# Context and state products on 32-column strips of TensorE, with three banks in turn and a new order in a block

## The chip, the cores and the metric

The kernel runs on one core of one Trainium2 chip. The metric is the device time of one execution in microseconds; lower is better. The profile is one execution taken by the hardware profiler, and its rows carry line numbers of the kernel before.

## The reference

One transformer layer on x of 8192 rows by 512 columns, all in float32. Six vectors (shift, scale and gate for each half) come from a small modulation product. Then:

```python
h = layernorm(x) * (1 + ca) + sa
qkv = h @ w_qkv.T + b_qkv                      # 16 heads of 32
q_prime, k_prime = elu(q) + 1.0, elu(k) + 1.0
kv_cumsum = cumsum(einsum('bhtd,bhte->bhtde', k_prime, v), axis=2)
context = einsum('bhtd,bhtde->bhte', q_prime, kv_cumsum)
norm = einsum('bhtd,bhtd->bht', q_prime, cumsum(k_prime, axis=2))
out = context / (norm[..., None] + EPS)
x = x + ga * (out @ w_out.T + b_out)
h = layernorm(x) * (1 + cb) + sb
x = x + gb * ((silu(h @ wg.T) * (h @ wu.T)) @ wd.T)   # hidden width 1536
```

The attention is linear: a row's context needs only the running sum of outer products of k' and v over the rows up to it, for each head.

## The kernel before, in words

The program is written engine by engine, and each engine's order is written out by hand; semaphores alone tie the engines together. An engine carries out its instructions in that order and stands at a wait until it is met, with all that follows behind it.

**Two phases.** Phase 1 does the attention half in 32 blocks of 256 rows, each of two chunks of 128. Phase 2 does the feed-forward half in 16 blocks of 512 rows. `phase1_blocks` (L278) calls each engine's `step` for block 0, then for 28 blocks in a loop of two blocks a pass (14 passes), and then for the last three. In step i the engines finish the attention of block i and at the same time project block i + 1 (`has_proj`) and turn the normalised x of block i + 2 (`has_x`).

**A float32 product by three.** Weights and activations of the projections are split in a high and a low part, and each product is three matmuls of one pass each. The attention products (scores, context, state) are float32 as they stand; TensorE does each in two passes, each a weight load and a multiply, so the trace counts two for one in the code.

**Attention of a chunk.** `scores` (L1034) multiplies k by q for each head: a head has 32 channels, so each product uses 32 rows of the array, and the four heads of a group write to banks 0 to 3. VectorE multiplies by the causal mask (`mask_scores`, L675). `from_state` (L1049) writes q times the running state into banks 0 and 1, and `context_matmul` (L1057) adds, for each of 16 heads, the masked scores times v: the masked scores of 128x128 are the stationary operand, and the 33 columns of v (32 and a column of ones that gives the norm) move. `add_to_state` (L1067) adds the chunk's k times v to the state: for each group of four heads the 128 channels of k are stationary, and 4 x 33 columns of v move, so that products of unlike heads arise too; VectorE masks them out (`mask_state`, L703) as it copies the state to SBUF for the next chunk.

**Banks.** PSUM has eight banks. 0 to 3 hold scores and context, 4 and 5 the state (`state_bank`, L178), 6 and 7 are a ring of two (`ring`, L179). All else goes through the ring: projections of q and k (`qk_matmul`, L1009, four groups of 24 matmuls of 256 columns), of v (`v_matmul`, L1018, two of 12 of 512 columns), the output projection (`out_matmul`, L1080, 12 of 512 columns a chunk), and the transposes of x, of k and of the context (`turn_x`, `turn_k`, `turn_ctx`).

**The order on TensorE** (`step`, L1125): turned context of the chunk before, scores of the first chunk, projection groups 0 and 1, `from_state`, context of the first chunk woven head by head with group 2, group 3, state, output projection of the chunk before, turned k, scores of the second chunk, v, turned context, `from_state`, turned k, context of the second chunk woven with the output projection of the first, state, turned x.

**ScalarE** reads the projections of q and k (`elu`), the turned k (`k_in`), the turned context (`ctx_split`) and the turned x (`turn_in`). **VectorE** adds the two parts of elu (`elu_sum`), masks, divides (`context`), adds the residual (`add_residual`), normalises and splits (`split_h`). **GpSimd** adds the bias to the residual; **SyncE** and GpSimd issue the DMAs. The change moves no DMA.

## Time and profile before

| | |
|---|---|
| median of 3 runs | 2384.27 us (2382.96 to 2390.19) |
| profiled execution | 2382.94 us |
| its span, first to last instruction | 2381.2 us |
| granted clock of TensorE, mean | 0.997 |
| instructions | 38881 |

In the profile PE is TensorE's multiply, PEld its weight load, which runs beside the multiplies; DVE is VectorE, ACT ScalarE, POOL GpSimd, SP SyncE. Multiplies are pipelined, so that the busy times of a row of them overlap; how fast they follow each other is read from their starts. In a timeline's row stand the start, the time from the first start to the last end, engine, line, operation, tiles, rows and columns of the stationary operand, shape of the result, and the number of instructions that are merged.

### The profile page before, as it was taken

The page shows a single profiled execution, that of the slowest core. Times are in us where ns is not written, and L with a number is a line of the kernel's source. Part 1 is how long each engine was busy: PE and PEld are TensorE (multiplying, and loading weights), DVE is VectorE, ACT ScalarE, POOL GpSimd, SP SyncE. Part 2 cuts the span into 40 slices and gives each one's busy share as a digit, 9 for nine tenths or more (in the row PEclk, how much of TensorE's full clock was granted, in tenths as well). Part 3 has the DMA queues.
Part 4 walks back from the last instruction along what each step waited for, and adds up shares of the span by engine and source line. Part 5 has one row for each costly group of instructions (what it writes and reads, how often), then busy time and mean ns, then how long its engine had stood idle before and what let it go on. Part 6 is the DMA issues. An engine that isn't in the chain of part 4 may idle for free.

```text
span 2381.2 us, 38881 instructions
## 1 busy us (share of the span) xinstructions
PE 2326.0 (98%) x15358; PEld 2045.9 (86%) x15358; DVE 1182.0 (50%) x2407; ACT 699.2 (29%) x1378; POOL 157.0 (7%) x180
## 2 busy tenths in 40 slices
PE   6999999999999999999999999999999999999998
PEld 5899999999989898989898888888888888888887
DVE  6655555555555555555555344344443444444443
ACT  5333333333323232323231222222222222222221
POOL 3100000000000000000010000000000000000000
PEclk9999999999999999999998999999999999999999
DMA  6211111111111111111114011111001111111000
GB/s 217 103 55 40 54 40 54 40 54 40 54 40 54 40 54 43 51 46 48 51 54 147 23 36 36 36 35 35 24 11 35 35 35 35 35 35 35 21 15 36
DMA packets 56487, 115.12 MB, mean 48 GB/s; under 512 B 4352, under 2 KB 4352, under 8 KB 56192
## 3 DMA queue, kind: packets, MB, share of 16 engines
q1 hardware_dynamic: 53840, 105.14, 13.2%
q0 software_dynamic: 2608, 9.44, 1.2%
q8 instruction: 27, 0.44, 0.1%
q14 instruction: 12, 0.10, 0.0%
HBM read 81.01 MB, written 33.56 MB: 48 GB/s over the span
## 4 chain that ended last, share of the span: by engine, by line
PE 95%; DVE 2%; ACT 1%; issue 1%; DMA 0%; SPq 0%; DVEq 0%; ACTq 0%
PE bank L1252 29%; PE bank L1013 17%; PE bank L1261 15%; PE bank L1082 9%; PE bank L1021 7%; PE bank L1062 6%; PE bank L1044 3%; PE bank L1054 2%; PE bank L1069 2%; PE bank L1077 1%; PE bank L1030 1%; PE bank L1240 1%; ACT hf L494 1%; PE bank L1002 1%; DMA stage_m<-in_wmod_t 0%
## 5 line engine op out<-in xcount | busy, mean ns | idle before, releaser
L936 DVE TENSOR_TENSOR hid<-bank,sil 128x512 f32<-128x512 f32 x192 | 132.8, 692 | 584.8 <-ACT sil L609 584.8
L1062 PEld LDWEIGHTS bank<-v_rows,masked 128*128 128x128 f32 x2048 | 335.7, 191 | 16.3
L609 ACT ACTIVATE sil<-bank 128x512 f32<-128x512 f32 x192 | 114.8, 598 | 775.3 <-PE bank L1252 775.3
L1013 PE MATMUL bank<-hh,wqkv_h 128*128 128x256 f32 x1024 | 315.4, 308 | 6.8 <-DVE hl L661 5.4
L1013 PE MATMUL bank<-hl,wqkv_h 128*128 128x256 f32 x1024 | 311.1, 304 | 0.0
L1062 PE MATMUL bank<-v_rows,masked 128*128 128x33 f32 x2048 | 303.6, 239 | 0.0
L1252 PE MATMUL bank<-g_h,wg 128*128 128x512 f32 x768 | 300.9, 392 | 0.0
L1261 PE MATMUL bank<-wd,hid_h 128*128 128x512 f32 x768 | 300.3, 391 | 0.2 <-DVE hid_l L941 0.2
L1252 PE MATMUL bank<-g_l,wg 128*128 128x512 f32 x768 | 299.3, 390 | 0.0
L1261 PE MATMUL bank<-wd,hid_l 128*128 128x512 f32 x768 | 299.0, 389 | 0.0
L1252 PE MATMUL bank<-g_l,wu 128*128 128x512 f32 x768 | 298.8, 389 | 0.0
L1252 PE MATMUL bank<-g_h,wu 128*128 128x512 f32 x768 | 298.8, 389 | 0.0
L1013 PE MATMUL bank<-hh,wqkv_l 128*128 128x256 f32 x1024 | 290.7, 284 | 0.0
L666 DVE TENSOR_TENSOR qk<-e_part,r_part 128x512 f32<-128x512 f32 x128 | 94.1, 736 | 243.3 <-ACT e_part L512 243.3
L1013 PEld LDWEIGHTS bank<-hh,wqkv_h 128*128 128x128 f32 x1024 | 197.6, 193 | 12.1 <-DVE hl L661 5.0
L505 ACT ACTIVATE e_part<-bank,neg_bqk_cols 128x256 f32<-128x256 f32 x256 | 107.5, 471 | 308.3 <-PE bank L1013 308.3
L1013 PEld LDWEIGHTS bank<-hh,wqkv_l 128*128 128x128 f32 x1024 | 197.9, 193 | 0.0
L1013 PEld LDWEIGHTS bank<-hl,wqkv_h 128*128 128x128 f32 x1024 | 197.8, 193 | 0.0
L678 DVE TENSOR_TENSOR masked<-bank,causal 128x512 f32<-128x512 f32 x256 | 158.5, 680 | 24.9 <-PE bank L1044 24.9
L1261 PEld LDWEIGHTS bank<-wd,hid_h 128*128 128x128 f32 x768 | 144.2, 188 | 30.1 <-DVE hid_l L941 0.6
L1252 PEld LDWEIGHTS bank<-g_h,wg 128*128 128x128 f32 x768 | 144.7, 188 | 29.6
L1252 PEld LDWEIGHTS bank<-g_h,wu 128*128 128x128 f32 x768 | 144.2, 188 | 30.0
(126 smaller groups left out, 3571.2 us busy)
## 6 DMA issues: line engine op xcount, KB each, us to landing
xb<-in_x SPq DMA_DIRECT2D x32, 512.0 KB, 4.0
xres<-in_x SPq DMA_DIRECT2D x64, 256.0 KB, 3.5
x_dram<-xres SPq DMA_DIRECT2D x64, 256.0 KB, 2.0
x1b<-x_dram SPq DMA_DIRECT2D x16, 1024.0 KB, 7.8
out_x<-y SPq DMA_DIRECT2D x15, 1024.0 KB, 5.1
piece<-in_w_ffn SPq DMA_DIRECT2D x32, 288.0 KB, 2.9
stage_m<-in_wmod_t SPq DMA_DIRECT2D x6, 1024.0 KB, 8.3
wg<-in_w_ffn POOLq DMA_DIRECT2D x1, 3072.0 KB, 10.7
```

The lines of the kernel that those rows point to most:

```text
L505: act.activation(e_part[:, g % 2, s], ring[b][:, s * TB:(s + 1) * TB], ACT.Relu, bias=neg_bqk_cols[:, s * KC + g:s * KC + g + 1], scale=-1.0)
L609: act.activation(sil[:, k % 2], bank[4 + 2 * (k % 2)][:], ACT.Silu, scale=W_SCALE)\
L666: dve.tensor_tensor(qk[:, parity, g], e_part[:, g % 2], r_part[:, g % 2], ALU.add)\
L678: dve.tensor_tensor(masked[:, :, j], bank[j][:, :].rearrange("p (g t) -> p g t", g=KC), causal[:].unsqueeze(1).broadcast_to((P, KC, CH)), ...
L936: dve.tensor_tensor(hid[:, k % 2], bank[5 + 2 * (k % 2)][:], sil[:, k % 2], ALU.mult)\
L1013: last = pe.matmul(ring[b][:, s * TB:(s + 1) * TB], ws[q][:, k, s * C + g * P:s * C + (g + 1) * P], hs[q][:, k], start=(r == 0), stop=(r = ...
L1021: last = pe.matmul(ring[b][:, :], hs[q][:, k, c * CH:(c + 1) * CH], ws[q][:, k, 2 * C:3 * C], start=(d == 0), stop=(d == 11))
L1044: last = pe.matmul(bank[j][:, g * CH:(g + 1) * CH], qk[rows, parity, g, 1, here], qk[rows, parity, g, 0, here], start=True, stop=True)
L1062: last = pe.matmul(bank[u][:, at_col:at_col + HV], masked[:, g, j], v_rows[:, parity, c, n * HV:(n + 1) * HV], start=False, stop=(n % (H / ...
L1082: last = pe.matmul(to_bank[:, :], (ctx_h, ctx_l, ctx_h)[q][:, c, k], (wout_h, wout_h, wout_l)[q][:, k], start=(d == 0), stop=(d == 11))
L1252: last = pe.matmul(bank[4 + 2 * (kf % 2) + s][:], w[:, k, kf * P:(kf + 1) * P], halves(g_hl[parity][half][:, k]), start=(k == 0 and half = ...
L1261: last = pe.matmul(bank[t][:], halves(hid_x[:, kf % 4, t * P:(t + 1) * P]), w_down[:, kf], start=(kf == 0 and half == 0), stop=(kf == KF - ...
```

## The change

**Strips.** The context of a head is now four matmuls instead of one: each takes 32 of the 128 columns of the masked scores as its stationary operand and writes to the 32 partitions of the result that belong to them. All four have the same 33 columns of v moving. The state update takes for each of the 16 heads its own 32 columns of k and 33 columns of v, so that only products of like heads arise, one below the other in a single bank; `spread_state` lays them out for `from_state`, with the same mask.

**Banks.** The state needs one bank now, and the ring has three: `bank_a`, `bank_b`, `bank_c` (6, 7, 5).

**Order.** The context of a chunk and its state update stand together, not woven with projections. The turned x stands ahead of the second chunk's `from_state`, the output projections stand alone, and ACT and DVE are written in the order in which TensorE now needs them.

```diff
-        state_bank = bank[4:6]
-        ring = bank[6:8]
+        state_bank = bank[4]
+        bank_a, bank_b, bank_c = bank[6], bank[7], bank[5]
...
             def step(i, half, parity, first, has_x, has_proj):
...
+                    k_in(i + 1, 0, bank_b, 1 - parity)
+                    ctx_split(2 * i, 0, bank_b)
...
                 if has_x:
                     turn_in(i + 2)
+                if has_proj:
+                    k_in(i + 1, 1, bank_b, 1 - parity)
...
-            def mask_state():
+            def spread_state():
+                rows = state_bank[:, 0:KC * HV].rearrange("p (g e) -> p g e", g=KC)
+                mask = head_mask[:].rearrange("p (j e) -> p j e", j=HG)
                 for u in range(2):
-                    last = dve.tensor_tensor(state[:, 2 * u:2 * u + 2],
-                                             state_bank[u][:, 0:2 * GV].rearrange("p (g e) -> p g e", g=2),
-                                             head_mask[:].unsqueeze(1).broadcast_to((P, 2, GV)), ALU.mult)
+                    g = slice(2 * u, 2 * u + 2)
+                    last = dve.tensor_tensor(state[:, g].rearrange("p g (j e) -> p g j e", j=HG),
+                                             rows[:, g].unsqueeze(2).broadcast_to((P, 2, HG, HV)),
+                                             mask.unsqueeze(1).broadcast_to((P, 2, HG, HV)), ALU.mult)
...
                 if has_proj:
-                    values(i + 1, 0, other, 1)
-                    values(i + 1, 1, other, 0)
-                ctx_low(2 * i, 0, ring[1])
...
+                    values(i + 1, 0, other, bank_c)
+                    values(i + 1, 1, other, bank_a)
+                    ctx_low(2 * i, 0, bank_b)
...
+                if has_x:
+                    split_h(i + 2)
                 context(2 * i + 1)
+                if has_proj:
+                    add_residual(2 * i, 0, bank_c)
+                    dve.wait_ge(state_done, 2 * i + 2)
+                    spread_state()
...
-                last = pe.matmul(bank[u][:, at_col:at_col + HV], masked[:, g, j], v_rows[:, parity, c, n * HV:(n + 1) * HV],
-                                 start=False, stop=(n % (H // 2) == H // 2 - 1), skip_group_check=True)
+                for t in range(CH // HD):
+                    rows = slice(HD * t, HD * (t + 1))
+                    last = pe.matmul(bank[u][rows, at_col:at_col + HV], masked[:, g, j, rows],
+                                     v_rows[:, parity, c, n * HV:(n + 1) * HV], start=False,
+                                     stop=(n % (H // 2) == H // 2 - 1), skip_group_check=True)
...
             def add_to_state(parity, c):
                 for g in range(KC):
-                    last = pe.matmul(state_bank[g // 2][:, (g % 2) * GV:(g % 2 + 1) * GV], k_rows[:, parity, c, g],
-                                     v_rows[:, parity, c, g * GV:(g + 1) * GV], start=False, stop=True,
-                                     skip_group_check=True)
+                    for j in range(HG):
+                        h = g * HG + j
+                        last = pe.matmul(state_bank[HD * j:HD * (j + 1), g * HV:(g + 1) * HV],
+                                         k_rows[:, parity, c, g, HD * j:HD * (j + 1)],
+                                         v_rows[:, parity, c, h * HV:(h + 1) * HV], start=False, stop=True,
+                                         skip_group_check=True)
                 last.then_inc(state_done, 1)
...
                 if has_proj:
...
                     if not first:
-                        pe.wait_ge(ctx_l_ready, 2 * i)
+                        pe.wait_ge(x1_ready, 2 * i - 1)
                     for d in range(24):
-                        qk_matmul(1, d, 0)
+                        qk_matmul(1, d)
...
+                add_to_state(parity, 0)
...
+                    for d in range(12):
+                        v_matmul(0, d, bank_c)
+                    if not first:
                         pe.wait_ge(x1_ready, 2 * i)
                     for d in range(12):
-                        v_matmul(0, d, 1)
+                        v_matmul(1, d, bank_a)
                     pe.wait_ge(k_rows_ready, 2 * n + 1)
...
+                if has_x:
+                    pe.wait_ge(xn_ready, 2 * i + 6)
+                    pe.wait_ge(v_ready, 2 * n + 1)
+                    turn_x(i + 2, 0)
+                    pe.wait_ge(v_ready, 2 * n + 2)
+                    turn_x(i + 2, 1)
 
                 from_state(2 * i + 1, parity, 1)
...
+                for h in range(H):
+                    context_matmul(2 * i + 1, parity, 1, h)
+                if has_proj:
+                    add_to_state(parity, 1)
+                pe.wait_ge(ctx_l_ready, 2 * i + 1)
...
+                    turn_k(n, 1, bank_b, other)
+                    if has_x:
+                        pe.wait_ge(hf_ready, 4 * n + 6)
+                    for d in range(12):
+                        out_matmul(0, d, bank_c)
```

How the order on TensorE moves, first at the first chunk's context, in the loop; before, from `from_state` on (a matmul of float32 counts once here; ISA and REGISTER_ALU set a wait's register):

```order
L1054 MATMUL bank<-state,qk 128x132 x4
L1154 REGISTER_ALU
L1062 MATMUL bank<-v_rows,masked 128x33
L1013 MATMUL bank<-hh,wqkv_h 128x256
L1062 MATMUL bank<-v_rows,masked 128x33
L1013 MATMUL bank<-hl,wqkv_h 128x256
L1013 MATMUL bank<-hh,wqkv_l 128x256
```

And the same place in the changed kernel:

```order
L1058 MATMUL bank<-state,qk 128x132 x4
L1068 MATMUL bank<-v_rows,masked 32x33 x64
L1078 MATMUL bank<-v_rows,k_rows 32x33 x16
L1168 REGISTER_ALU
L1017 MATMUL bank<-hh,wqkv_h 128x256
L1017 MATMUL bank<-hl,wqkv_h 128x256
```

The 16 products of 128 partitions among the projections became 64 of 32 partitions in one run, and the state update, which stood behind group 3, follows at once.

Then the second chunk, from the turned context on; before:

```order
L1077 MATMUL bank<-ident,ctx_rows 128x128 x4
L1051 ISA
L1054 MATMUL bank<-state,qk 128x132 x4
L1030 MATMUL bank<-ident,qk 128x128 x4
L1062 MATMUL bank<-v_rows,masked 128x33 x4
L1082 MATMUL bank<-wout_h,ctx_h 128x512
L1062 MATMUL bank<-v_rows,masked 128x33
L1082 MATMUL bank<-wout_h,ctx_l 128x512
```

In the changed kernel:

```order
L1087 MATMUL bank<-ident,ctx_rows 128x128 x4
L1198 REGISTER_ALU
L1006 MATMUL bank<-ident,xn 128x128 x8
L1055 ISA
L1058 MATMUL bank<-state,qk 128x132 x4
L1068 MATMUL bank<-v_rows,masked 32x33 x64
L1078 MATMUL bank<-v_rows,k_rows 32x33 x16
L1034 MATMUL bank<-ident,qk 128x128 x4
L1221 REGISTER_ALU
L1092 MATMUL bank<-wout_h,ctx_h 128x512
```

The turned x moved from the end of the block to ahead of `from_state`; the turned k and the output projection now stand behind the context and end the block.

## Rows read from the trace of the kernel before

**Rows 1.** Page, part 1: busy time of each engine, its share of the span.

```profile
PE 2326.0 (98%) x15358; PEld 2045.9 (86%) x15358; DVE 1182.0 (50%) x2407; ACT 699.2 (29%) x1378; POOL 157.0 (7%) x180
```

**Rows 2.** Page, part 4: the chain that ended last, shares of the span.

```profile
PE 95%; DVE 2%; ACT 1%; issue 1%; DMA 0%; SPq 0%; DVEq 0%; ACTq 0%
```

**Rows 3.** Table by stretches: to the loop's first pass, one block, phase 2.

```profile
core 0: us, PE busy (x) PEld busy (x) DVE busy (x) ACT busy (x) POOL busy (x), PEclk, DMA share, GB/s
30.00:165.00 135.00, 129.06 (x1074) 118.50 (x1073) 80.70 (x163) 58.17 (x130) 26.51 (x16) 1.00 0.28 97
598.70:638.10 39.40, 38.65 (x328) 35.75 (x328) 21.34 (x48) 13.07 (x29) 3.50 (x4) 1.00 0.14 47
1313.00:2380.00 1067.00, 1061.16 (x4802) 880.58 (x4800) 458.21 (x824) 258.12 (x441) 18.16 (x30) 1.00 0.09 31
```

**Rows 4.** Timeline of TensorE in one steady block, 600 to 637 us.

```profile
600.36 0.39 PE L1013 MATMUL bank<-hh,wqkv_h 128*128 128x256 f32 x1
...
606.22 1.06 PE L1054 MATMUL bank<-state,qk 128*128 128x132 f32 x8
607.12 0.30 PE L1062 MATMUL bank<-v_rows,masked 128*128 128x33 f32 x2
...
613.52 0.28 PE L1013 MATMUL bank<-hh,wqkv_h 128*128 128x256 f32 x1
...
616.40 1.06 PE L1069 MATMUL bank<-v_rows,k_rows 128*128 128x132 f32 x8
617.22 0.48 PE L1082 MATMUL bank<-wout_h,ctx_h 128*128 128x512 f32 x1
...
620.06 0.60 PE L1030 MATMUL bank<-ident,qk 128*128 128x128 f32 x4
620.59 1.17 PE L1044 MATMUL bank<-qk 32*128 32x128 f32 x32
621.69 0.50 PE L1021 MATMUL bank<-wqkv_h,hh 128*128 128x512 f32 x1
...
629.08 0.98 PE L1062 MATMUL bank<-v_rows,masked 128*128 128x33 f32 x8
...
635.33 1.15 PE L1069 MATMUL bank<-v_rows,k_rows 128*128 128x132 f32 x8
636.32 1.04 PE L1002 MATMUL bank<-ident,xn 128*128 128x128 f32 x8
```

**Rows 5.** Groups of weight loads by shape: busy, mean ns of one.

```profile
L1062 PEld LDWEIGHTS bank<-v_rows,masked 128*128 128x128 f32 x2048 | 335.7, 191 | 16.3
...
L1201 PEld LDWEIGHTS bank<-ones_row,w_held 128*1 128x1 f32 x2 | 0.1, 80 | 0.1
```

**Rows 6.** Timeline cut at 620.607, 620.715 (scores' loads), 629.10, 629.12 (a head's multiplies).

```profile
620.58 0.20 PEld L1044 LDWEIGHTS bank<-qk 32*128 32x128 f32 x4 [0.17 <-issue]
...
620.58 0.31 PEld L1044 LDWEIGHTS bank<-qk 32*128 32x128 f32 x8 [0.17 <-issue]
...
629.08 0.20 PE L1062 MATMUL bank<-v_rows,masked 128*128 128x33 f32 x1
...
629.08 0.31 PE L1062 MATMUL bank<-v_rows,masked 128*128 128x33 f32 x2
```

**Rows 7.** Waits of TensorE: the longest one, times, longest us.

```profile
PE bank L1077 <- ACT hf L494: 21.4, 30, 0.8
```

**Rows 8.** Timeline of VectorE at the end of that block.

```profile
636.00 0.23 DVE L688 TENSOR_SCALAR den<-bank 128x8 f32<-128x8 f32 x2
...
636.55 0.76 DVE L697 TENSOR_TENSOR ctx_rows<-bank,rden 128x256 f32<-128x256 f32 x2
...
639.54 0.69 DVE L661 TENSOR_TENSOR hl<-hf,hh 128x512 fp32r<-128x512 f32 x1
```

**Rows 9.** DMA queues: instruction packets at 30 to 165; queues at 165 to 1190.

```profile
q8 instruction: 9, 0.15, 0.4%
...
q1 hardware_dynamic: 25897, 48.77, 14.3%
```

More of the change, by code:

```diff
@@ L862, in step @@
                 piece_range(i)
-                if not has_proj:
+                if has_proj:
+                    elu_sum(i + 1, 1, other)
+                else:
                     weights_held()
+                context(2 * i)
+                dve.wait_ge(state_done, 2 * i + 1)
+                spread_state()
                 if has_proj:
                     elu_sum(i + 1, 2, other)
-                context(2 * i)
-                if has_proj:
                     elu_sum(i + 1, 3, other)
-                dve.wait_ge(state_done, 2 * i + 1)
-                mask_state()
                 if not first:
-                    add_residual(2 * i - 1, 1, ring[1])
+                    add_residual(2 * i - 1, 1, bank_a)
                 if not has_proj:
@@ L1001, in turn_x @@
                         k = 2 * u + q
-                        last = pe.transpose(banks[u][:, q * TB + t * P:q * TB + (t + 1) * P],
+                        last = pe.transpose((bank_c, bank_a)[u][:, q * TB + t * P:q * TB + (t + 1) * P],
                                             xn[:, t, k * P:(k + 1) * P], ident[:])
@@ L1087, in _ @@
             pe.wait_ge(consts_ready, 2)
-            for u in range(2):
-                last = pe.matmul(state_bank[u][:, 0:2 * GV], masked[:, 0, 0],
-                                 masked[:, 0].rearrange("p j t -> p (j t)")[:, 0:2 * GV], start=True, stop=True)
-            last.then_inc(state_zeroed, 1)
+            pe.matmul(state_bank[:, 0:KC * HV], masked[:, 0, 0],
+                      masked[:, 0].rearrange("p j t -> p (j t)")[:, 0:KC * HV], start=True, stop=True)\
+              .then_inc(state_zeroed, 1)
             pe.wait_ge(xn_ready, 2)
@@ L1126, in step @@
                 n, other = i + 1, 1 - parity
[L1127 removed]
+                if first:
+                    pe.wait_ge(v_ready, 2)
+                else:
                     if has_proj:
[L1129 removed]
+                        pe.wait_ge(hf_ready, 4 * n + 4)
                     else:
[L1131 to L1132 removed]
+                        pe.wait_ge(v_ready, 2 * i + 2)
+                    turn_ctx(2 * i - 1, bank_a)
                 scores(i, parity, 0)
[L1134 to L1140 removed]
+                pe.wait_ge(k_rows_ready, 2 * i + 2)
                 if has_proj:
[L1142 removed]
                     for d in range(24):
@@ L1165, in step @@
-                pe.wait_ge(k_rows_ready, 2 * i + 2)
-                add_to_state(parity, 0)
-                if has_proj and not first:
-                    pe.wait_ge(ctx_l_ready, 2 * i)
+                        qk_matmul(3, d)
+                    if not first:
+                        pe.wait_ge(ctx_l_ready, 2 * i)
+                        for d in range(12):
+                            out_matmul(1, d, bank_a)
                     pe.wait_ge(qk_read, 4 * n + 3)
-                    for d in range(12):
-                        out_matmul(1, d, ring[1])
@@ L1172, in step @@
-                if not has_proj:
+                    turn_k(n, 0, bank_b, other)
+                else:
                     turn_block0(1)
+                scores(i, parity, 1)
                 if has_proj:
                     pe.wait_ge(qk_read, 4 * n + 4)
-                    turn_k(n, 0, ring[0], other)
-                scores(i, parity, 1)
-                if has_proj:
-                    if first:
-                        pe.wait_ge(qk_read, 4 * n + 3)
-                    else:
+                    for d in range(12):
+                        v_matmul(0, d, bank_c)
+                    if not first:
@@ L1192, in step @@
[L1192 removed]
+                    pe.wait_ge(x1_ready, 2 * i - 1)
+                    turn_ctx(2 * i, bank_c)
+                if has_x:
[4 more added lines that the diff above has]
+                    turn_x(i + 2, 1)
                 from_state(2 * i + 1, parity, 1)
[L1195 to L1198 removed]
+                if not has_proj:
@@ L1204, in step @@
+                pe.wait_ge(ctx_l_ready, 2 * i + 1)
                 if first:
                     pe.wait_ge(wout_ready, 1)
-                for h in range(H):
-                    context_matmul(2 * i + 1, parity, 1, h)
-                    if h == 3:
-                        pe.wait_ge(ctx_l_ready, 2 * i + 1)
-                    if 3 <= h < 15:
-                        out_matmul(0, h - 3, ring[1])
-                    if h == 8 and not has_proj:
-                        turn_block0(3)
-                if has_proj:
-                    add_to_state(parity, 1)
@@ L1229, in turn_block0 @@
                 for t in range(NT):
-                    last = pe.transpose(ring[0][:, t * P:(t + 1) * P], x1n[:, t, k * P:(k + 1) * P], ident[:])
+                    last = pe.transpose(bank_b[:, t * P:(t + 1) * P], x1n[:, t, k * P:(k + 1) * P], ident[:])
                 last.then_inc(f_turned, 1)
```

130 lines of the change are left out of this document (52 added, 78 removed).

## Prediction

> **What bounds the kernel now.** I read the page first: TensorE works 98% of the span, VectorE 50%, ScalarE 29% [rows 1]. The chain of waits says the same in time that counts: 95% of what ended last is TensorE's own work, DVE and ACT together 3% [rows 2]. The table by stretches then separates the two phases [rows 3]. A steady block of the first phase (256 rows of x) lasts 39.4 us; TensorE is busy for 38.65 of it, VectorE for 21.34, ScalarE for 13.07. The second phase (1067 us) is not touched by the change. So a change can pay only by taking TensorE time out of the first phase, and VectorE has 18 us of room in each block.
>
> The timeline of TensorE over one block shows where that time is [rows 4]. From 600.36 to 606.22 stand 48 projection matmuls alone: 5.86 us, 0.122 us each. From 607.12 to 613.52 stand 24 more with the 16 heads' context products woven in: 6.40 us, so the context costs 6.40 - 24 x 0.122 = 3.47 us. The second chunk's context is woven with the output projection, 629.08 to 635.33, 6.25 us; the 12 output matmuls alone take 617.22 to 620.06, 2.84 us, so the context costs 3.41 us. Weaving hides nothing: a head is two passes, and 32 passes in 3.4 to 3.5 us are 0.107 to 0.109 us each. What sets this is the weight load. The load of 128 columns takes 191 ns from start to end, of one column 80 ns [rows 5]: 111 ns for 127 columns, 0.87 ns a column, so a load occupies TensorE's load path for 0.11 us while the multiply of 33 columns behind it needs 0.03 (a head's first multiply has started at 629.08, its second by 629.12 [rows 6]). The state updates take 616.40 to 617.22 and 635.33 to 636.32, 0.82 and 0.99 us [rows 4].
>
> **The sum, against the profiled execution (2382.9 us; its span is 2381.2, the median of the three runs 2384.3, so 1.3 goes on at the end).**
>
> 1. Removed: 3.47 + 3.41 + 0.82 + 0.99 = 8.69 us a block, 32 blocks, less one state update that the last block has not: **-277 us**.
>
> 2. Removed: the wait of the context's transpose for ScalarE's copy of the next x, 21.4 us in 30 times [rows 7]. The turned x is now issued ahead of the second chunk's context, and from_state, the strips, the turn of k and the output projection (0.9 + 1.6 + 0.4 + 2.8 us) stand between it and the transpose that waited. What is late next there is VectorE, which now splits h before it does the context of the second chunk: the split ended at 640.23 and the turned x [rows 4] at about 637.3, so 2.9 us; the context adds 636.00 to 637.31, 1.3 us [rows 8]: 4.2 against 5.7 us, so it is in time by 1.5. **-21 us**.
>
> 3. Added: the same products on strips. A head is now four matmuls of two passes, 128 pairs of load and multiply a chunk, the state update 32: 160 pairs a chunk, 10,208 in all. A load of 32 columns is 32 x 0.87 = 28 ns, the multiply 30. The trace has no column strip. The nearest rows are the scores, on row strips of 32: four loads have started by 620.61 and end 0.20 us after the first one's start, hardly more than one full load's 0.19, and eight end after 0.31 [rows 5, 6], so four strips load side by side and the next four follow 0.11 us later. If column strips do the same, four pairs go in 28 to 30 ns, 7 to 7.5 ns a pair; if they take turns, 28 to 34 (34 is 1.10 us by 32 pairs of scores, all included [rows 4]). I take 8, near the lower end, since a strip is an own part of the array in either direction and the only strips in this trace run side by side: **+82 us** (bounds +68 and +347).
>
> 4. Added: the way in and out of strips. Scores start at 620.59, 0.09 us after their four transposes at 0.11 us would let them, and end at 621.69: 1.10 us for eight groups of 0.11, 0.22 over [rows 4]. A burst of strips costs 0.31 us so, 64 bursts: **+20 us**.
>
> 5. Added: instructions. A pass of the loop (two blocks) issues 656 pairs now, twice 328 [rows 3]; with 480 more it is 1136. Between 30 and 165 us the kernel fetched 9 instruction packets of some 16 KB while TensorE did 1074 pairs (119 a packet), 0.4% of 16 engines in 135 us, 0.96 us a packet; in the 13 passes that follow it fetched none: the loop stayed where it was [rows 3, 9]. A loop 1.7 times as long may stay too (0), or be fetched anew in each of 14 passes, 10 packets of 0.96 us: 134 us if nothing hides them. Most packets hold 14 us of work and hide; the four bursts of a pass (160 pairs in 1.6 us) outrun theirs. I let each wait three quarters of a packet: 56 x 0.7 = **+40 us**.
>
> 6. Waits that the new order adds. The second projection group now waits until VectorE has added the residual of the first chunk; that add (0.7 us) needs an output projection that ends a transpose, scores and 24 projections (0.4 + 1.1 + 2.9 us) earlier. The first value projection waits for the last group to be read, with the output projection and scores between. The second turn of x waits for VectorE to take the second value product: 0.69 us, as for the other operations of 128x512 [rows 8], against two turns of 0.44, some 0.2 us late with the semaphore: **+6 us** (0 to 10). ScalarE and VectorE get the same operations in another order, the spreading of the state over the same 2 x 264 elements: nothing, under VectorE's 18 us of room, of which a block of 33 us still leaves 11. DMA issues on SP and POOL neither change nor move against each other.
>
> 2382.9 - 277 - 21 + 82 + 20 + 40 + 6 = 2233, with the 1.3 **2234 us, 6.3% faster**.
>
> Two rules of the Trainium skill speak against it. TensorEngine Tiling (Array Packing), section Instruction Overhead, gives every matmul about 60 cycles of overhead, warns against taking the factor from a dimension that is already small, and here the moving side is 33 columns; at 60 cycles of 2.4 GHz (an estimate, 25 ns a pair) item 3 would be 255 us and, with item 5 at 5, the whole 2372. The scores neither refute nor show it: 28 ns a pair on average, but four of them started almost together [rows 6]. The Trainium skill's Runtime: NRT & Kernel Launch, section Instruction fetch mechanics, gives TensorE a memory of 2048 instructions, refilled in blocks of 256: a pass has 1312 of load and multiply now and would have 2272, which no longer fits, so by that rule the loop is fetched anew; that 1312 stayed agrees [rows 9], and what 2272 do no row shows.
>
> **The rivals.**
>
> *In turn (slower).* Place: the strips' load path in TensorE. If the four column strips share the path that loads full tiles now, a pair costs its own 28 ns and more, 28 to 34. At 31 item 3 is 316 us; the instructions then keep up (item 5 falls to 5): 2382.9 - 277 - 21 + 316 + 20 + 5 + 6 + 1 = 2433. It decides from about 26 ns a pair, where the items cancel. For it: full loads here never overlap each other, and all four strips read the same 128 partitions, while row strips read 32 each. Against: loads cost by column, and row strips do overlap. Chance 0.14.
>
> *A floor for each pair (slower).* The four overlap, but TensorE's issue spends a fixed time on every pair, whatever its size: the scores' average, 0.11 us for four, is then a floor and not their load. At 28 ns item 3 is 286 us, in all 2403. For it: no stretch of this trace goes faster than 28 ns a pair. Against: loads of the scores start in fours within a few ns. The Trainium skill's overhead rule, above, has this form. Chance 0.08.
>
> *Half side by side.* Two of four overlap, so that a pair takes 16 ns: item 3 is 163 us, in all 2315. Chance 0.13.
>
> *Instructions bind.* The strips run at 8 ns, but each packet of a refetched loop is waited for, at 134 us: 2328. The Trainium skill's rule on the 2048 instructions is its condition. For it: nothing in a burst hides a packet. Against: 0.96 us is short beside 14. Chance 0.10.
>
> *Nothing moves (within 0.3%).* The price falls by accident on the point where gains and costs cancel, 25 to 27 ns. Chance 0.05. That the change does not do what it says I exclude: the order of the built program shows the strips.
>
> **How the numbers follow.** Forecast 0.50: 2234, its own range 2170 (7 ns, nothing for instructions) to 2300 (10 ns, 85 us for instructions). Faster by over 0.3% (about what a measurement of this kernel can tell from no change): 0.50 + 0.13 + 0.10 = 0.73. Slower by over 0.3%: 0.14 + 0.08 = 0.22. Same: 0.05. The range that holds 8 in 10 begins at 2170 and takes in the two middle rivals, the floor and the low end of *in turn*, to 2415; left out are its upper part and some below 2170.
>
> **What would show it.** In the profile after: the loads of the strip lines start in fours with some 30 ns between fours (in turn: 28 ns or more between single ones); from from_state's end to the state update's end 1.6 us (in turn 5); a block lasts 34 to 35 us; the wait of the context's transpose for ScalarE is gone; instruction packets appear between 165 us and the end of the loop, some 10 a pass, with TensorE idle for less than a microsecond beside each. The forecast is wrong if a burst takes over 3 us, if blocks wait for VectorE, or if idle time beside packets sums to over 100 us.

## The result and the profile after

The change makes the kernel faster: 2259.69 us median of four runs (2257.79 to 2267.78) against 2383.61 (2382.89 to 2390.19). The ratio is 0.9481, 95% interval 0.9452 to 0.951. The prediction was 2234 with a range of 2170 to 2415; it claimed 149 us, and 124 came. The profiled execution of the changed kernel took 2267.78 us (span 2266.1) and is the slowest of the four, 8 over the median: its granted clock is 0.985, that of the other three 0.987 or 0.988. So sums of idle time and clock read from this trace are set against 2267.78 and not against the median. Its first `from_state` starts at 61.55 us, against 55.00 in the kernel before.

The busy time of TensorE, from the page's first part, is now

```profile
PE 2173.0 (96%) x23012; PEld 1876.5 (83%) x23012; DVE 1188.7 (52%) x2407; ACT 698.4 (31%) x1378; POOL 159.4 (7%) x180
```

153 us less than in [rows 1], with 7654 more pairs; VectorE and ScalarE have the work they had. The timeline of TensorE around a context (compare [rows 4]) shows where it went:

```profile
565.11 1.06 PE L1058 MATMUL bank<-state,qk 128*128 128x132 f32 x8
566.11 1.28 PE L1068 MATMUL bank<-v_rows,masked 128*32 128x33 f32 x127
567.19 0.21 PE L1078 MATMUL bank<-v_rows,k_rows 128*32 128x33 f32 x2
567.21 0.19 PE L1068 MATMUL bank<-v_rows,masked 128*32 128x33 f32 x1
567.23 0.45 PE L1078 MATMUL bank<-v_rows,k_rows 128*32 128x33 f32 x30
567.60 0.39 PE L1017 MATMUL bank<-hh,wqkv_h 128*128 128x256 f32 x1
567.82 0.28 PE L1017 MATMUL bank<-hl,wqkv_h 128*128 128x256 f32 x1
```

The context of a chunk, 128 pairs, takes 566.11 to 567.19: 1.08 us, 8.4 ns a pair, where it took 3.4 to 3.5. The state update takes 0.41 where it took 0.82 to 0.99. The way in is 0.10 us (eight `from_state` pairs of 0.112 would let the strips start at 566.01), and the second projection stands 0.22 behind the first instead of 0.12.

What came in is in the waits of TensorE. "Issue" means that it waited for nothing that the profile shows:

```profile
PE bank L1048 <- issue: 22.4, 13, 2.1
PE bank L1087 <- issue: 15.6, 13, 1.6
PE bank L1078 <- issue: 13.3, 15, 1.1
```

The wait of [rows 7] for ScalarE is gone. In its place stand idle stretches in the scores (L1048), ahead of the context's transpose (L1087) and within the state update (L1078): 51 us, each about once a pass of the loop, 53 with a smaller one. The timeline shows the first two next to each other, right behind the loop's backward jump, since `turn_ctx` at L1087 is the first work of a pass. The last line is the instruction queue in 588 to 592.2 us:

```profile
590.39 0.40 PE L1092 MATMUL bank<-wout_l,ctx_h 128*128 128x512 f32 x1
592.12 0.65 PE L1087 MATMUL bank<-ident,ctx_rows 128*128 128x128 f32 x4 [1.33 <-issue]
592.71 0.95 PE L1048 MATMUL bank<-qk 32*128 32x128 f32 x24
595.64 0.81 PE L1048 MATMUL bank<-qk 32*128 32x128 f32 x8 [1.99 <-issue]
596.38 0.58 PE L1017 MATMUL bank<-hh,wqkv_h 128*128 128x256 f32 x1
...
q8 instruction: 1, 0.02, 2.7%
```

That these are waits for code can be seen in the trace: each of the 39 stretches between 165 and 1190 us ends 1.1 to 2.0 us behind the end of an instruction packet, while packets come some 7 us apart. The one ahead of the context's transpose here ends 1.8 us behind a packet of 1.8 us (2.7% of 16 engines in 4.2 us) that started at 588.5.

The table by stretches (PEclk is the granted clock, 1.00 for 2.4 GHz and 0.50 for 1.2) shows what follows them:

```profile
592.00:594.00 2.00, 1.53 (x28) 1.27 (x29) 0.75 (x2) 0.60 (x1) 0.00 (x0) 1.00 0.62 192
594.00:596.00 2.00, 0.36 (x5) 0.36 (x7) 0.14 (x1) 0.00 (x0) 0.00 (x0) 0.90 0.54 167
596.00:598.00 2.00, 2.00 (x15) 1.77 (x11) 1.74 (x3) 0.00 (x0) 0.00 (x0) 0.50 0.77 272
598.00:600.00 2.00, 2.00 (x15) 2.00 (x14) 0.74 (x2) 0.00 (x0) 0.24 (x1) 0.74 0.16 56
```

Behind the jump TensorE runs some 3 us at 1.2 GHz, on projections that need the full clock. The mean granted clock is 0.985, where it was 0.997. A mean of 0.985 over 2266.1 us is 2 x 0.015 x 2266 = 68 us at half clock, against 14 before; half of that is lost, so 27 us more than before. Some 7 of the 68 lie in the first 62 us (granted clock 0.94 there, 1.00 before). In 165 to 1150 us ten of the twelve stretches in the scores have such a fall of the clock beside their end, within 1.5 us, and no fall starts anywhere else in that time.

Instruction packets now run all through the loop, 150 in 165 to 1165 us, some 10.8 in a pass of 72 us, where [rows 9] had none:

```profile
q8 instruction: 150, 2.46, 1.1%
```

### The profile page after: what moved, and what is told of

It reads as the page before. It is cut to its first block, busy times and chain, and to the rows that moved or that the text cites. A ratio compares the mean times of both kernels' runs of the same rounds, so it can differ in the third digit from the quotient of the medians.

```text
span 2266.1 us, 54214 instructions
## 1 busy us (share of the span) xinstructions
PE 2173.0 (96%) x23012; PEld 1876.5 (83%) x23012; DVE 1188.7 (52%) x2407; ACT 698.4 (31%) x1378; POOL 159.4 (7%) x180
## 4 chain that ended last, share of the span: by engine, by line
PE 93%; DVE 3%; issue 3%; ACT 0%; DMA 0%; POOL 0%; SPq 0%; DVEq 0%; ACTq 0%
PE bank L1259 31%; PE bank L1017 17%; PE bank L1268 15%; PE bank L1025 8%; PE bank L1092 8%; PE bank L1068 3%; PE bank L1048 3%; PE bank L1058 2%; PE bank L1034 1%; PE bank L1006 1%; PE bank L1087 1%; PE bank L1247 1%; PE bank L1078 1%; DVE qk L665 1%; DMA stage_m<-in_wmod_t 0%
## 5 line engine op out<-in xcount | busy, mean ns | idle before, releaser
L1017 PE MATMUL bank<-hh,wqkv_h 128*128 128x256 f32 x1024 | 307.4, 300 | 5.8 <-DVE hl L660 4.3
L1017 PE MATMUL bank<-hl,wqkv_h 128*128 128x256 f32 x1024 | 299.5, 292 | 1.4 <-issue 1.4
L1017 PE MATMUL bank<-hh,wqkv_l 128*128 128x256 f32 x1024 | 299.2, 292 | 0.0
L665 DVE TENSOR_TENSOR qk<-e_part,r_part 128x512 f32<-128x512 f32 x128 | 104.4, 817 | 220.3 <-ACT e_part L512 220.3
L1017 PEld LDWEIGHTS bank<-hh,wqkv_h 128*128 128x128 f32 x1024 | 206.4, 202 | 12.7 <-DVE hl L660 4.7
L1017 PEld LDWEIGHTS bank<-hh,wqkv_l 128*128 128x128 f32 x1024 | 206.4, 202 | 1.5 <-issue 1.5
L1017 PEld LDWEIGHTS bank<-hl,wqkv_h 128*128 128x128 f32 x1024 | 206.7, 202 | 0.0
L1259 PEld LDWEIGHTS bank<-g_l,wu 128*128 128x128 f32 x768 | 144.2, 188 | 29.8
L1259 PEld LDWEIGHTS bank<-g_l,wg 128*128 128x128 f32 x768 | 144.3, 188 | 29.2
```

The source lines that it names most:

```text
L665: dve.tensor_tensor(qk[:, parity, g], e_part[:, g % 2], r_part[:, g % 2], ALU.add)\
L1017: last = pe.matmul((bank_b, bank_c)[g % 2][:, s * TB:(s + 1) * TB], ws[q][:, k, s * C + g * P:s * C + (g + 1) * P], hs[q][:, k], start=(r ...
L1259: last = pe.matmul(bank[4 + 2 * (kf % 2) + s][:], w[:, k, kf * P:(kf + 1) * P], halves(g_hl[parity][half][:, k]), start=(k == 0 and half = ...
```

## The experiments

Two theories stood against each other on the 26 us that are missing. **Theory J**: what waits is the loop's jump, whose target has to be fetched, and the clock falls on what that leaves. **Theory B**, the prediction's: the bursts of strips outrun their packets, wherever they stand; the clock is another matter or the strips' own doing. All ten runs do the whole computation.

**1. The loop written out.**

```diff
-            with eng.Fori(0, (NB - 4) // 2) as j:
+            for j in range((NB - 4) // 2):
```

> The changed kernel with the 28 blocks of the loop written out one after the other, so that TensorE never jumps back in the first phase; the same work in the same order. Theory J (the jump is what waits): of the three idle stretches of a pass, 1.2 us ahead of the context's turn and 1.7 us in the scores stand right behind the jump and go, 14 x 2.9 = 41 us; the third, 0.9 us in the state update, stays or moves to other bursts; and if the stretches at half clock follow the idle ones, most of their 27 us go too: 2260 - 41 - 20 to 27 = about 2195. Theory B (bursts of strips outrun their packets, as the prediction has it): the packets per pair are the same, so the idle time per block stays: 2250 to 2265. If the half clock comes from the strips themselves, 2215 to 2225 with the same granted clock of 0.985.

Measured: 2218.27 us, ratio 0.9311 (0.9292 to 0.9329), granted clock 0.997. The loop is written out on every engine. The largest of TensorE's waits in 165 to 1150 us are

```profile
PE bank L1078 <- issue: 18.8, 14, 2.2
PE bank L1068 <- issue: 4.3, 4, 1.4
...
PE bank L1048 <- issue: 2.1, 1, 2.1
```

41 us less by the written-out loop alone, with 126 packets in 165 to 1150 us where the looped kernel has 147. In the same time that one waits 20.7 us in the scores, 14.4 ahead of the context's transpose and 12.2 in the state update, 47 in all. Here the wait ahead of the transpose is gone and that in the scores is 2.1; the one in the state update grew to 18.8, and 11 us appeared in other places, 32 in all (over the whole run 34 against 53). The clock came back although the bursts stand unwoven as before, and although the 1.3 us idle stretches in the state update stay. So theory J holds for the stretches behind the jump and for the clock, and theory B for the 34 us of idle time that a kernel without a jump still has. Of the 49 us between the two profiled executions some 18 are idle time and 27 the clock (34 us lost at 0.985, 7 at 0.997). With 2218 against 2195 expected, J undercounted the stretches that remain.

A block that nothing disturbs can be read here:

```profile
437.37 1.06 PE L1058 MATMUL bank<-state,qk 128*128 128x132 f32 x8
...
470.35 1.06 PE L1058 MATMUL bank<-state,qk 128*128 128x132 f32 x8
```

32.98 us from one first chunk's `from_state` to the next block's, 6.4 less than the 39.4 of [rows 3].

**2. Four blocks a pass.** The loop as it was, its body written twice.

```diff
-            with eng.Fori(0, (NB - 4) // 2) as j:
-                step(2 * j + 1, j, 1, False, True, True)
-                step(2 * j + 2, j + 1, 0, False, True, True)
+            with eng.Fori(0, (NB - 4) // 4) as j:
+                for m in range(2):
+                    step(4 * j + 2 * m + 1, 2 * j + m, 1, False, True, True)
+                    step(4 * j + 2 * m + 2, 2 * j + m + 1, 0, False, True, True)
```

> The changed kernel with four blocks a pass of the loop instead of two, seven jumps instead of fourteen. By theory J half of what lies behind the jumps goes, the idle time (some 2.9 us a jump, 20 us) and the half clock after it (some 10 us), with the state update's idle time as it falls: 2230 to 2245, between the changed kernel's 2260 and the written-out one's 2218. If what was gained by writing out comes from something else, such as the waits against a register's value, the time stays at 2255 to 2262.

Measured: 2232.56 us (0.9367, 0.9337 to 0.9398), clock 0.992. The lines are one further down:

```profile
PE bank L1079 <- issue: 11.9, 14, 1.2
PE bank L1049 <- issue: 10.8, 6, 2.1
PE bank L1088 <- issue: 6.8, 6, 1.5
```

The two stretches behind the jump come six times instead of thirteen and cost 17.6 us instead of 38; the one in the state update is what it was (11.9 against 12.2 in 165 to 1150 us). They go with the jumps, as J has it.

**3. The loop shifted in the code.**

```diff
             pe.wait_ge(consts_ready, 2)
+            for _ in range(25):
+                pe.matmul(state_bank[:, 0:KC * HV], masked[:, 0, 0], ..., start=True, stop=True)
```

> The changed kernel with 25 more matmuls (of the kind that clears the state's bank, 50 pairs, 100 instructions) at its very start, where TensorE waits 9 us for the first x anyhow. They do nothing but shift the loop in the code, so that the piece of code that holds its first instruction holds 128 pairs of the loop behind it instead of some 50. Theory J: of the two idle stretches behind the jump the first, 1.2 us, is the fetch of the piece jumped to and stays; the second, 1.7 us in the scores, is the fetch of the piece after it, which now has 12 us of projections to hide behind, and goes: 2260 - 22 = 2238, or 2225 if the stretches at half clock go with it. If the two stretches are something else (a wait for VectorE's context, the way into the row strips), the shift changes nothing: 2257 to 2262.

Measured: 2254.07 us (0.9448, 0.9431 to 0.9465), clock 0.986.

```profile
PE bank L1078 <- issue: 33.3, 26, 2.4
PE bank L1087 <- issue: 3.9, 6, 0.9
```

These are the waits in 165 to 1150 us. The stretch in the scores went, as expected, and the other one behind the jump fell from 15.6 to 3.9, though the jumps are all still there. But the state update now waits twice a pass, 33.3 us instead of 12.2, and of the 22 us or more that were expected only 6 came. Each of the 35 stretches between 165 and 1190 us ends 1.2 to 1.8 us behind the end of an instruction packet. So these are waits for pieces of code: where a piece ends decides which work waits, and the jump has no fixed price. Over the whole run the idle time is 48 us instead of 53. The mean clock hides a difference: the added matmuls bring a granted clock of 0.77 in the first 30 us (1.00 without them), ahead of the loop, while in 165 to 1150 us it is 0.99 against 0.98.

**4. The kernel before, written out.** The edit of experiment 1 on the kernel before.

> The kernel before with its 28 blocks written out in the same way, no strips. It separates the price of fetching from that of the strips: now each piece of code is fetched, 328 pairs a block, some 2.6 packets in 39.4 us. Theory J: packets appear all through the first phase, and nothing waits for them, since 119 pairs of projections or woven context take 10 us or more: 2380 to 2388, clock 0.997. If fetching costs by itself (contention with the other transfers, a stall at each piece): 2400 or more. If the written-out form helps by itself, by the branch and its registers: under 2378.

Measured: 2389.24 us (1.0015, 1.0004 to 1.0026), clock 0.995. In 165 to 1150 us:

```profile
PE bank L1077 <- ACT hf L494: 16.9, 25, 0.7
...
q8 instruction: 66, 1.08, 0.5%
```

66 packets, and no wait for issue: the only wait is the old one for ScalarE. The median lies a little over what was expected, but not by fetching. The timeline has the first `from_state` and two steady ones:

```profile
60.09 1.17 PE L1054 MATMUL bank<-state,qk 128*128 128x132 f32 x8
...
649.99 1.06 PE L1054 MATMUL bank<-state,qk 128*128 128x132 f32 x8
...
689.32 1.07 PE L1054 MATMUL bank<-state,qk 128*128 128x132 f32 x8
```

A block lasts 39.33 us, as the kernel before has it (39.33 and 39.43 in turn), so that fetching costs nothing there. The first `from_state` stands 5.1 us later than in the kernel before, at a granted clock of 0.94 up to there, more than the 3.5 us between the two profiled executions; at a mean clock of 0.997 the written-out kernel takes 2382 us. Writing out gives this kernel nothing. The price lies where a packet meets a jump or narrow work.

**5. Strips of 64 columns.**

```diff
-                for t in range(CH // HD):
-                    rows = slice(HD * t, HD * (t + 1))
+                for t in range(CH // (2 * HD)):
+                    rows = slice(2 * HD * t, 2 * HD * (t + 1))
```

> The context on strips of 64 columns instead of 32: two matmuls a head, 64 pairs a chunk instead of 128, so that a pass of the loop has 880 pairs instead of 1136. The state update is as in the changed kernel. A load of 64 columns is 64 x 0.87 = 56 ns; two side by side make 28 ns a pair, 1.8 us a chunk instead of 1.1, +46 us in 64 chunks. Theory J, if the shorter loop stays where it is: no packets, the 54 us of idle time and the 27 us of half clock go, 2260 + 46 - 81 = 2225, granted clock 0.997. If the loop is fetched all the same: 2300. If the strips themselves lower the clock: 2250 with 0.985.

Measured: 2269.22 us (0.9508, 0.9489 to 0.9528), clock 0.994. Timeline and waits:

```profile
569.28 2.06 PE L1068 MATMUL bank<-v_rows,masked 128*64 128x33 f32 x64
571.27 0.46 PE L1078 MATMUL bank<-v_rows,k_rows 128*32 128x33 f32 x32
```

```profile
PE bank L1048 <- issue: 17.3, 13, 1.5
PE bank L1087 <- issue: 6.4, 13, 0.8
```

The loop did not stay: 122 packets, and the stretches behind the jump remain at 24 us. The strips cost 1.99 us a chunk, 31 ns a pair, 0.91 more than on 32 columns. Between the profiled executions: 2268 + 58 (64 x 0.91) - 29 (idle) - 20 (68 us at half clock are now 27) = 2277, and 2275 was measured. The result lies between the two figures expected because the fetch got cheaper without going away. A pass of 880 pairs, 1760 instructions of load and multiply, is fetched anew; one of 752 pairs (next run) is not.

**6. The order alone.** The context at full width in the new order, with the state update on strips.

```diff
-                for t in range(CH // HD):
-                    rows = slice(HD * t, HD * (t + 1))
+                for t in range(1):
+                    rows = slice(0, CH)
```

> The changed kernel's order, banks and state update on strips, but the context on the full width of 128 columns as before: 32 pairs a chunk, 752 pairs a pass. The order alone and what the context's strips are worth. Theory J: no packets in the loop, granted clock 0.997, a context of 3.45 us instead of 1.08, 64 x 2.37 = +152: 2260 + 152 - 81 = 2331. A rival in which the new order costs or gives by itself (the ring, the turned x, the wait removed) shows as a difference from that: under 2310 or over 2350.

Measured: 2399.52 us (1.0068, 1.0051 to 1.0085), slower than the kernel before, clock 0.966. There is one instruction packet in 165 to 1150 us and no wait of TensorE at all. The table by stretches, behind a first chunk's context (300.97 to 304.56 us) and from its state update on:

```profile
304.00:306.00 2.00, 2.00 (x43) 1.92 (x43) 1.90 (x8) 0.00 (x0) 0.00 (x0) 0.78 0.00 0
306.00:308.00 2.00, 2.00 (x12) 2.00 (x11) 0.66 (x2) 0.00 (x0) 0.00 (x0) 0.50 0.00 0
308.00:310.00 2.00, 2.00 (x16) 2.00 (x16) 0.00 (x0) 0.38 (x2) 0.00 (x0) 0.86 0.00 0
```

TensorE is never idle there, and yet its clock falls to 1.2 GHz, behind a context and a state update that stand alone. A mean of 0.966 over 2397.7 us is 163 us at half clock, 82 lost; less the 7 that the kernel before loses, 2399.5 - 75 = 2324, near the 2331 expected. So the sum of the parts was right, and the clock, which no step of the prediction had, takes more than the order gives.

**7. The order, woven again.**

```diff
+                if has_proj:
+                    pe.wait_ge(qk_read, 4 * n + 1)
                 for h in range(H):
                     context_matmul(2 * i, parity, 0, h)
+                    if has_proj:
+                        for d in range(3 * h // 2, 3 * (h + 1) // 2):
+                            qk_matmul(2, d)
...
                 for h in range(H):
                     context_matmul(2 * i + 1, parity, 1, h)
+                    if has_proj:
+                        for d in range(3 * h // 4, 3 * (h + 1) // 4):
+                            out_matmul(0, d, bank_c)
```

> The run with the context at full width in the new order, with one thing undone: the context's matmuls are woven again, with projection group 2 in the first chunk and with the output projection in the second. The same matmuls, the same banks, the state update on strips. The unwoven one took 2399.5 with a granted clock of 0.966, no idle stretch and no packet; 46 stretches at half clock, 166 us. Theory W (TensorE's clock falls in an order that lets narrow work stand alone for long, whatever is fetched): the granted clock comes back to 0.995 or more, the 75 us go, 2320 to 2345, of which some 20 would be the wait for ScalarE before the output projection. If the fall has another cause, such as the state update on strips or the third bank, it stays at 0.966 and 2385 to 2400.

Measured: 2357.33 us (0.9886, 0.9868 to 0.9903).

```profile
core 0: 2353.8 us, clock 0.993
```

The clock comes back from 0.966 to 0.993, 33 us at half clock instead of 163, and 42 us of time. In 165 to 1150 us it is 1.00 against 0.94; what half clock is left lies outside that time. So at full width the weaving, which hides no TensorE time, holds the clock. The rest was not as expected: without half clock the woven order stands at 2357 - 16 = 2341 and the unwoven one at 2399.5 - 82 = 2318. Those 23 us, 0.7 a block, do not show as a wait (2.7 us in 13 times, for VectorE's context); where they lie stays open.

**8. Runs on one strip.** All heads on the first strip, then on the second, and so on.

```diff
-                for h in range(H):
-                    context_matmul(2 * i, parity, 0, h)
+                for t in range(CH // HD):
+                    for h in range(H):
+                        context_matmul(2 * i, parity, 0, h, (t,))
```

> The changed kernel with the context's loops exchanged: all 16 heads on the first strip of columns, then all on the second, and so on; the same 128 pairs a chunk. If four pairs go at once because they lie on four different strips, neighbours on one strip must take turns: 28 to 34 ns a pair, 3.6 to 4.4 us a chunk instead of 1.1, 64 x 2.5 to 3.3 = +160 to +210, less some 10 us of idle time that the longer bursts hide: 2410 to 2460. If a pair of this size is short by itself wherever it lies, nothing changes: 2255 to 2265.

Measured: 2384.95 us (1.0003, 0.9993 to 1.0013), clock 0.996. From the timeline:

```profile
570.84 3.86 PE L1068 MATMUL bank<-v_rows,masked 128*32 128x33 f32 x125
...
574.61 0.44 PE L1078 MATMUL bank<-v_rows,k_rows 128*32 128x33 f32 x25
```

The state update's first rows start at 574.51, so that 128 pairs take some 3.7 us, 29 ns a pair instead of 8.4. The same instructions in another order lose the whole gain. It is the four strips that work side by side, 3.5 times as fast, and not the size of a pair. The time lies below the 2410 expected since longer bursts leave packets time (25 us of idle instead of 53) and the clock stays at 0.996. Between the profiled executions: 2268 + 166 - 28 - 25 = 2381, and 2380 was measured.

**9. Strips in the old order.** The kernel before, with its woven context on strips.

```diff
-                last = pe.matmul(bank[u][:, at_col:at_col + HV], masked[:, g, j], ...
+                for t in range(CH // HD):
+                    rows = slice(HD * t, HD * (t + 1))
+                    last = pe.matmul(bank[u][rows, at_col:at_col + HV], masked[:, g, j, rows], ...
```

> The kernel before, its order, its two banks and its state at full width, with the context alone put on strips of 32 columns and woven as it was: behind the eight pairs of each head stand one or two projections. It asks whether the strips need the new order. Theory S (the way from full width to strips and back costs some 0.3 us each time, as the scores and the bursts have it): 16 such ways a chunk instead of one, 16 x 0.31 + 1.08 = 6.0 us where the full width takes 3.45: 2384 + 64 x 2.6 = 2550. If the ways hide beside the projections, weaving costs nothing: 2384 - 64 x 2.37 = 2232, and with strips so spread no packet is late but behind the jump: 2232 + 30 = 2262.

Measured: 2570.48 us (1.0782, 1.0757 to 1.0807). The timeline of one head after another:

```profile
563.39 0.27 PE L1064 MATMUL bank<-v_rows,masked 128*32 128x33 f32 x8
563.59 0.38 PE L1013 MATMUL bank<-hh,wqkv_h 128*128 128x256 f32 x1
563.90 0.27 PE L1064 MATMUL bank<-v_rows,masked 128*32 128x33 f32 x8
564.10 0.39 PE L1013 MATMUL bank<-hl,wqkv_h 128*128 128x256 f32 x1
564.32 0.28 PE L1013 MATMUL bank<-hh,wqkv_l 128*128 128x256 f32 x1
564.53 0.27 PE L1064 MATMUL bank<-v_rows,masked 128*32 128x33 f32 x8
```

A head with one projection takes 0.51 us, with two 0.63; the projections are 0.12 each, the strips 0.07, which leaves 0.32 for the way in and out, 16 times a chunk. This loop too is fetched anew (109 packets in 165 to 1150 us), with 30 us of idle time ahead of the context's transpose behind the jump, which the 2550 expected did not have. Strips only pay when they stand together, as the new order has them.

**10. The state update later.** On top of experiment 1.

```diff
-                if has_proj:
-                    add_to_state(parity, 1)
                 pe.wait_ge(ctx_l_ready, 2 * i + 1)
...
                     for d in range(12):
                         out_matmul(0, d, bank_c)
+                    add_to_state(parity, 1)
```

> The written-out kernel (2218 us), with the second chunk's state update moved behind the turn of k and the output projection. There the one idle stretch that was left in each second block stood, 1.34 us in the state update, 14 times, 19 us: context, state update, scores and transposes in a row issue pairs faster than their packets come. Theory J: 24 pairs of output projection at 0.23 us give the packet 2.8 us to come, and the stretch goes: 2195 to 2202. VectorE spreads the state after the residual already, so that nothing new waits for it. If the packet is late wherever the burst ends, the stretch moves to the next burst: 2213 to 2220.

Measured: 2207.07 us, ratio 0.9257 (0.924 to 0.9273), clock 0.997: the fastest version, 7.4% under the kernel before.

```profile
PE bank L1078 <- issue: 8.2, 7, 2.3
PE bank L1068 <- issue: 4.7, 5, 1.2
PE bank L1017 <- issue: 3.2, 3, 1.5
```

In 165 to 1150 us half of the idle time went (16.5 us instead of 32 in these rows and the smaller ones), not all: stretches in the state update, the context and the projections remain, so the result lies between the two figures expected. (The 2.8 us of output projection are 12 pairs, not 24.) A block that nothing disturbs lasts 33.26 us here (`from_state` at 706.76 and 740.02), 0.28 more than the 32.98 of experiment 1, so that standing apart costs the state update some 9 us in all.

## Why the prediction was right, and where it was not

**Items 1, 3 and 4, the strips** carried the forecast and held. The price of a pair was taken at 8 ns and measured 8.4 in the context; way in and out 0.31, measured 0.32 in experiment 9. A burst from `from_state`'s end to the state update's end is 1.59 us where 1.6 was forecast. The state update's 32 pairs took 0.41 us, 12.8 ns each with the change of shape behind them. Only the picture of it was wrong: the loads do not start in fours with 30 ns between, but evenly, as cuts of the load timeline at 566.13, 566.15 and 566.19 show:

```profile
566.10 0.13 PEld L1068 LDWEIGHTS bank<-v_rows,masked 128*32 128x32 f32 x4
...
566.10 0.15 PEld L1068 LDWEIGHTS bank<-v_rows,masked 128*32 128x32 f32 x7
...
566.10 0.19 PEld L1068 LDWEIGHTS bank<-v_rows,masked 128*32 128x32 f32 x12
```

Eight more in 60 ns, 7 to 8 ns each. That speaks against *a floor for each pair* and *half side by side*. *In turn* is what experiment 8 built: 29 ns a pair, as that rival priced it. The overhead rule in the Trainium skill's TensorEngine Tiling (Array Packing), section Instruction Overhead, estimated at 25 ns a pair, does not hold for neighbours on different strips: the trace has 8.4.

**Items 2 and 6, the waits**: the wait for ScalarE went, and VectorE came in time. The new waits were put at 6 us, and none of them shows in the loop. Items 1 to 4 and 6 together are -190 us, 5.9 a block; the undisturbed block is 6.4 shorter, -205. The remaining 0.4 a block was not traced to one place. A block was to last 34 to 35 us; with idle time and half clock the 31 from 61.55 to 1168.12 us last 35.7 on average.

**Item 5, the instructions, was too small and in the wrong place**: +40 was put on four bursts a pass that outrun their packets, each for less than a microsecond. Measured are 53 us of idle time, of which 38 stand behind the loop's jump, in stretches of 1.2 and 1.7 us, which the prediction did not price, and 13.3 in one burst of the four, at the end of transposes, `from_state` and a context with no projection between them. That bursts outrun their packets does show: without any jump 34 us remain, 25 of them in the context and the state update (experiment 1). Experiments 1 and 2 remove the stretches behind the jump with the jumps, 3 removes most of them by shifting the code and puts the time into the state update, 4 shows that packets cost nothing where the context is woven with wide work. The forecast of some 10 packets a pass, and of a loop that no longer stays, was right. *Instructions bind* (134 us) was too high by 81. The Trainium skill's Runtime: NRT & Kernel Launch, section Instruction fetch mechanics, says that a taken branch to code that isn't held breaks the sequential prefetch, and names this as a reason to unroll; experiment 1 agrees with 41 us. Its memory of 2048 instructions agrees with the 2272 that were fetched anew; the 1760 of experiment 5, which were fetched anew as well, are fewer (1804 with waits, registers and the branch), and the 1504 of experiment 6 stayed. Where between these two the limit lies, and whether it moves with the place of the loop in its blocks, no run here shows.

**The missing term is the clock.** No item of the sum has it. It fell from 0.997 to 0.985, 27 us in the profiled execution, and that is the size of the miss, by luck: item 5 is 13 too small and the other items together give 15 too little, which cancels. The sum -205 + 53 + 27 = -125 closes to 10 us against the profiled executions, which differ by 115, and no better: some 3 of it are what the later first `from_state` costs beside its half clock, the rest was not traced. That the medians differ by 124, one less than the sum, is chance. At the low end of the range, 7 ns makes item 3 71 us and not 68, and 7 ns with nothing for instructions gives 2183 and not 2170; neither decides anything. "Weaving hides nothing", in *what bounds the kernel now*, was right of TensorE's time and wrong as a whole: at full width the weaving held the clock, which is worth 65 us, half of the 130 us at half clock that it saves, though only 42 came as time (experiments 6 and 7). That the changed kernel loses 27 goes with the stretches behind the jump: its falls in the loop stand beside those in the scores, and the clock came back in experiment 1 when they went. Why it loses less than experiment 6 is not shown; its bursts are shorter. Which activity the clock follows is not settled: in experiment 8 the context stood alone for 3.7 us, as long as in experiment 6, and the clock stayed at 0.996.

Left open: why packets take 0.9 to 1.9 us, the longer ones mostly behind the jump. The table by stretches shows the DMA engines 54 to 77% busy there; whether the loads of x delay the packets was not tried.

## What to carry to other kernels

Small matmuls on column strips pay if neighbours lie on different strips and the whole group stands together: price a pair at a full load's time divided by four for its columns and once more by four for the strips (0.11 us by 16 is 7 ns here, where 8.4 were measured), and add 0.3 us for every change to full width and back. More instructions in a loop have a price of their own once the loop no longer stays; it sits behind the jump and under narrow work, so count a pass's instructions and try the loop written out. When work is unwoven, read the granted clock as well as the busy time: what hid nothing may have kept the clock up.

## What the runs showed that was not expected

- TensorE's clock fell to 1.2 GHz with no idle time at all (experiment 6: clock 0.966, PE busy in every microsecond from 304 to 310 us).
- A loop of 1760 instructions of load and multiply was fetched anew in every pass, one of 1504 was not (122 packets against 1).
- 100 instructions that only stand ahead of the loop took 33 us of idle time away from behind the jump and put 27 into the state update.
- The order of the same 128 pairs changes their time from 1.08 to 3.7 us.
